# An audio layer with 32 routed experts: three sums in turn, deeper row buffers, and one chunk's row scatters placed in a later block

**Profile.** One profiled execution on the slowest core, in us unless ns is written; L12 is line 12 of the kernel. 1 busy time (PEld: TensorE's weight loads), 2 busy tenths in 40 slices (PEclk: granted clock), 3 DMA queues, 4 the chain that ended last, 5 costly groups with the idle time before them and its releaser, 6 DMA issues. The chain is left out here.

```text
span 1227.0 us, 14889 instructions
## 1 busy us (share of the span) xinstructions
PE 908.4 (74%) x4079; PEld 546.8 (45%) x4079; DVE 545.2 (44%) x1341; ACT 422.6 (34%) x1046; POOL 520.7 (42%) x398
## 2 busy tenths in 40 slices
PE   4899999999998399978560087478777777766771
PEld 3543344444333255545330065356555555555550
DVE  4756666556631538999770031023233333332330
ACT  2155555445544325332220032223333333333331
POOL 4220110100000434078777627236666666666663
PEclk9889899888878589585555588788999999999996
DMA  5343050130000100032333297547666766766776
GB/s 150 114 150 105 20 158 18 67 109 3 3 2 0 55 1 14 18 98 77 105 97 93 79 411 213 134 98 119 113 113 116 114 117 114 118 110 112 117 117 96
DMA packets 77493, 118.60 MB, mean 97 GB/s; under 512 B 13972, under 2 KB 61140, under 8 KB 75734
## 3 DMA queue, kind: packets, MB, share of 16 engines
q0 software_dynamic: 31392, 42.84, 21.2%
q1 hardware_dynamic: 44293, 61.44, 17.9%
q10 hardware_dynamic: 1728, 13.37, 2.9%
HBM read 63.87 MB, written 60.91 MB: 102 GB/s over the span
## 5 line engine op out<-in xcount | busy, mean ns | idle before, releaser
L857 DVE TENSOR_REDUCE a_mx<-a_mb 128x1 f32<-128x512 f32 x256 | 163.1, 685 | 111.1 <-PE a_mb L441 108.9
L1156 POOL DMA_INDIRECT moe_rows<-m_row,m_slot_i x160 | 173.6, 1085 | 76.0 <-issue 76.0
L1952 PE MATMUL e_gu<-e_w_all,e_xT 128*128 x648 | 174.8, 393 | 0.1
L2077 POOL DMA_INDIRECT moe_sum<-e_y,e_rows x81 | 125.7, 1551 | 92.1 <-DMA moe_sum<-e_y,e_rows 52.7
L685 ACT ACTIVATE a_probs<-a_tb 128x512 f32<-128x512 f32 x256 | 135.7, 591 | 84.0 <-PE a_tb L467 82.9
L2077 POOL DMA_INDIRECT out<-e_y,e_rows x81 | 125.9, 1554 | 89.0 <-ACT e_y L2049 57.5
L1941 PE MATMUL e_x<-m_cst,e_rows 128*128 128x128 f32 x324 | 69.9, 298 | 102.9 <-DMA e_rows<-moe_rows 102.3
L2037 ACT ACTIVATE e_silu<-e_gu 128x128 f32<-128x128 f32 x162 | 44.9, 277 | 249.9 <-PE e_gu L1952 249.9
L2141 DVE COPY e_xT<-e_x 128x256 f32<-128x256 f32 x162 | 68.8, 425 | 135.1 <-PE e_x L1941 134.4
L2147 DVE SCALAR_TENSOR_TENSOR e_hid<-e_gu,e_rows,e_silu 128x128 f32<-128x128 f32 x162 | 56.8, 351 | 143.9 <-ACT e_silu L2037 143.9
L1952 PEld LDWEIGHTS e_gu<-e_w_all,e_xT 128*128 128x128 f32 x648 | 112.8, 194 | 9.9 <-issue 0.6
(11 more groups left out here) (310 smaller groups left out, 1423.7 us busy)
## 6 DMA issues: line engine op xcount, KB each, us to landing
e_rows<-moe_rows SPq DMA_DIRECT2D x162, 146.0 KB, 2.5
e_w_all<-in_w_exp ACTq DMA_DIRECT2D x8, 1536.0 KB, 18.8
a_parts<-a_split SPq DMA_DIRECT2D x16, 512.0 KB, 3.0
a_q_op<-a_parts SPq DMA_DIRECT2D x96, 64.0 KB, 2.5
a_k_op<-a_parts SPq DMA_DIRECT2D x84, 64.0 KB, 2.3
moe_rows<-in_fill SPq DMA_DIRECT2D x33, 146.0 KB, 4.3
moe_rows<-m_row,m_slot_i POOLq DMA_INDIRECT x160, 2.8
out<-b_hs SPq DMA_DIRECT2D x5, 416.0 KB
```

What stands on the lines that cost most here:

```text
L857: V.tensor_reduce(mx[:, G % 2, e, pl, c:c + 1], mb[i % 3][:], AX_X, ALU.max).then_inc(m_freed, 1)
L1156: nc.gpsimd.indirect_dma_start(moe.rows[:], bass.IndirectOffsetOnAxis(ap=moe.slot_i[:, c % 2, b, k:k + 1], axis=0), moe.row[:, c % ROWBUF, ...
L1952: m = nc.tensor.matmul(ps_gu[n % 2][:, 0:2 * INNER], xT[:, n % 3, 128 * k:128 * k + 128], w_all[:, bass.ds(e, 1), 2 * INNER * k:2 * INNER ...
L2077: nc.gpsimd.indirect_dma_start((out, acc)[n % 2][:], bass.IndirectOffsetOnAxis(ap=rows[:, n % XBUF, C + E:C + E + 1].bitcast(I32), axis=0) ...
```

**Old kernel.**

| what | value |
|---|---|
| time, median of three runs | 1255.62 us (1245.62 to 1256.99) |
| the profiled execution's own time | 1228.85 us |
| its span | 1227.0 us |
| TensorE (PE) busy | 908.4 us, 74% of the span |
| VectorE (DVE) busy | 545.2 us, 44% |
| GpSimd (POOL) busy | 520.7 us, 42% |
| adds into the two sums (L2077) | 81 x 1551 ns and 81 x 1554 ns |
| final merge, `out<-moe_sum` | 4 transfers of 520 KB, 9.0 us to landing |
| chain that ended last, largest items | `DMA moe_sum<-e_y,e_rows` 15%, `DMA out<-e_y,e_rows` 5%, `DMA e_rows<-moe_rows` 4% |

**Computes.**

```python
h = tok(x)                       # attention with one general token: 513 tokens per batch entry
h = h + attn(layernorm(h))       # relative attention
x = layernorm(h)
topk_idx, topk_w = gate(x)       # 8 of 32 experts per token, through the 2 best of 4 groups
outs = einsum('eti,ehi->eth', silu(x @ gate_e) * (x @ up_e), down_e)
final = (gathered * topk_w[:, :, None]).sum(1)      # the token's 8 experts, weighed
h = h + final + mlp_shared(x)    # the shared expert sees every token
```

**Modification.** A third sum, `acc2`, is set to zero early in the attention's block, and the adds go to `out`, `acc` and `acc2` in turn. At the end `acc` is merged into `out`, then `acc2`. The row buffers grow from 8 to 12 and the result buffers from 4 to 6. The scatters of chunk 3 move into the expert block, ahead of those of chunk 4. The shared expert's first eight multiplications move from GpSimd to VectorE, where the choice of experts for chunk 4 and the ordering of the tiles now stand between multiplications, and TensorE's counterparts stand at earlier tiles (2, 4 and 6 in place of 4, 6 and 7), as does the filling of the spare rows, which follows them.

```diff
-XBUF, YBUF, PIECES = 8, 4, 4
+XBUF, YBUF, PIECES = 12, 6, 4
+SUMS = 3
...
+                sp.dma_start(moe.acc2[:], d["zero"]).then_inc(moe.filled, 16)
...
-                    if c > 0:
+                    if 0 < c < NCH - 1:
                         pool.wait_ge(x2_ready, c * B)
                         scatter_rows(nc, pool, moe, c - 1)
...
-        RANK_AT, COUNT_AT, ORDER_AT, BY_DVE = 4, 6, 7, 8
+        RANK_AT, COUNT_AT, ORDER_AT = 2, 4, 6
...
-                        sp.wait_ge(added[n % 2], 16 * ((n - XBUF) // 2 + 1))
+                        sp.wait_ge(added[n % SUMS], 16 * ((n - XBUF) // SUMS + 1))
...
-                for t in range(BY_DVE):
-                    pool.wait_ge(s_read, t + 1)
...
-                scatter_rows(nc, pool, moe, NCH - 1)
+                for c in (NCH - 2, NCH - 1):
+                    scatter_rows(nc, pool, moe, c)
...
-                    if n >= 2:
-                        pool.wait_ge(added[n % 2], 16 * (n // 2))
+                    if n >= SUMS:
+                        pool.wait_ge(added[n % SUMS], 16 * (n // SUMS))
                     nc.gpsimd.indirect_dma_start(
-                        (out, acc)[n % 2][:],
+                        (out, acc, acc2)[n % SUMS][:],
...
                 for i in range(PIECES):
                     nc.gpsimd.dma_start(piece(out, i), piece(acc, i), accum_op=ALU.add,
+                                         max_dma_last_dim=6656).then_inc(merged[i], 16)
+                for i in range(PIECES):
+                    pool.wait_ge(merged[i], 16)
+                    nc.gpsimd.dma_start(piece(out, i), piece(acc2, i), accum_op=ALU.add,
                                          max_dma_last_dim=6656).then_inc(stored, 16)
...
-                choose_experts(nc, dve, moe, NCH - 1, link)
-                weigh_experts(nc, dve, moe, NCH - 1, link)
-                find_slots(nc, dve, moe, NCH - 1, link, ps_rank)
-                count_tiles()
-                order_tiles()
-                for t in range(BY_DVE, TILES):
+                for t in range(TILES):
                     multiply_shared(t)
+                    if t == RANK_AT - 1:
+                        choose_experts(nc, dve, moe, NCH - 1, link)
+                    if t == RANK_AT + 1:
+                        weigh_experts(nc, dve, moe, NCH - 1, link)
+                        find_slots(nc, dve, moe, NCH - 1, link, ps_rank)
+                    if t == COUNT_AT + 1:
+                        count_tiles()
+                    if t == ORDER_AT + 1:
+                        order_tiles()
```

More of the change, by code:

```diff
@@ L1035, in __init__ @@
         self.acc = nc.dram_tensor("moe_sum", [TP + 128, C], F32).ap()
+        self.acc2 = nc.dram_tensor("moe_sum2", [TP + 128, C], F32).ap()
         self.loaded = sem("loaded")
@@ L1747, in experts @@
         cv, hc = moe.cv, moe.hc
-        acc, xt, shared_w = moe.acc, moe.xt, moe.shared_w
+        acc, acc2, xt, shared_w = moe.acc, moe.acc2, moe.xt, moe.shared_w
         w_all = sb("w_all", [128, E, WU])
@@ L1817, in experts @@
         y_ready = sem("y_ready")
-        added = [sem("added0"), sem("added1")]
+        added = [sem(f"added{i}") for i in range(SUMS)]
+        merged = [sem(f"merged{i}") for i in range(PIECES)]
         stored = sem("stored")
@@ L1860, in _ @@
                 sp.wait_ge(sched_ready, 1)
-                sp.wait_ge(moe.filled, 48)
+                sp.wait_ge(moe.filled, 64)
                 sp.wait_ge(spare_stored, 16 * E)
@@ L2047, in copy_out @@
                     if n >= YBUF:
-                        act.wait_ge(added[n % 2], 16 * ((n - YBUF) // 2 + 1))
+                        act.wait_ge(added[n % SUMS], 16 * ((n - YBUF) // SUMS + 1))
                     nc.scalar.activation(y[:, n % YBUF, :], ps_y[n % 2][:, 0:C], ACT.Copy).then_inc(y_ready, 1)
@@ L2071, in add_rows @@
                     if n == 0:
-                        pool.wait_ge(moe.filled, 48)
+                        pool.wait_ge(moe.filled, 64)
                         for i in range(2):
                             pool.wait_ge(s_stored[i], 16 * (TILES // 2))
-                    if n >= 2:
-                        pool.wait_ge(added[n % 2], 16 * (n // 2))
+                    if n >= SUMS:
+                        pool.wait_ge(added[n % SUMS], 16 * (n // SUMS))
                     nc.gpsimd.indirect_dma_start(
-                        (out, acc)[n % 2][:],
+                        (out, acc, acc2)[n % SUMS][:],
                         bass.IndirectOffsetOnAxis(ap=rows[:, n % XBUF, C + E:C + E + 1].bitcast(I32), axis=0),
-                        y[:, n % YBUF, :], None, compute_op=ALU.add).then_inc(added[n % 2], 16)
+                        y[:, n % YBUF, :], None, compute_op=ALU.add).then_inc(added[n % SUMS], 16)
                 for n in range(NT):
                     add_rows(n)
-                for i in range(2):
-                    pool.wait_ge(added[i], 16 * ((NT + 1 - i) // 2))
+                for i in range(SUMS):
+                    pool.wait_ge(added[i], 16 * ((NT + SUMS - 1 - i) // SUMS))
                 for i in range(PIECES):
                     nc.gpsimd.dma_start(piece(out, i), piece(acc, i), accum_op=ALU.add,
+                                         max_dma_last_dim=6656).then_inc(merged[i], 16)
+                for i in range(PIECES):
+                    pool.wait_ge(merged[i], 16)
+                    nc.gpsimd.dma_start(piece(out, i), piece(acc2, i), accum_op=ALU.add,
                                          max_dma_last_dim=6656).then_inc(stored, 16)
@@ L2125, in multiply_shared @@
                     dve.wait_ge(s_read, t + 1)
-                    dve.wait_ge(s_turned, t - 1)
+                    if t >= 2:
+                        dve.wait_ge(s_turned, t - 1)
                     V.tensor_tensor(s_h[:, t % 2, :], s_silu[:, t % 2, :], s_up[:, t % 2, :], ALU.mult).then_inc(s_made, 1)
-                choose_experts(nc, dve, moe, NCH - 1, link)
-                weigh_experts(nc, dve, moe, NCH - 1, link)
-                find_slots(nc, dve, moe, NCH - 1, link, ps_rank)
-                count_tiles()
-                order_tiles()
-                for t in range(BY_DVE, TILES):
-                    multiply_shared(t)
+                for t in range(TILES):
+                    multiply_shared(t)
+                    if t == RANK_AT - 1:
[7 more added lines that the diff above has]
+                        order_tiles()
                 def copy_rows(n):
@@ L2259 @@
            "one": _np.ones((128, 1)), "ones": _np.ones((128, CH)), "base": row(CAP * ex)}
+    a["zero"] = _np.zeros((TP + 128, C), f)
     a["fill"] = _np.zeros((128, XW), f)
```

**Outcome.** Run time went down by 8.1%.

The changed kernel takes 1149.35 us (median of four runs, 1134.29 to 1160.66) against 1250.62 us for the kernel before, run beside it (median of four, 1233.42 to 1256.99). The ratio is 0.9188, with a 95% interval of 0.8936 to 0.9441. Medians here are over all runs, while a ratio given with an interval compares only the quicker runs of each kernel, because runs of one kernel fall into a quicker and a slower group. The profiled execution of the changed kernel took 1143.56 us.

A forecast was written before the change was run, and what follows sets the result against it. Bounds: GpSimd's scatters closing the attention block, and the round trip of adds in the expert loop. 1255.6 - 30 (scatters, net) - 73 (loop) + 10 (second merge) gave about 1162 us, range 1125 to 1200.

The forecast's parts named there:

- The round trip as the limit of the loop: Expert loop: an add waits for the previous into its sum, 4.9 us per two tiles; three sums leave GpSimd's 1.85 us.
- The size of the loop's gain: Expert loop, 162 tiles: from 2.5 to 2.05 us a tile with imperfect overlap, 73 us gained.
- The fourth chunk's scatters: Close of the attention block: moving 32 scatters out frees 41 us; they then run beside the shared expert.
- What the shared expert gives back: Shared expert: TensorE waits for VectorE's sequence of eight multiplies and choice of experts; 10 us lost, net 30 us gained.
- The second merge: End of the kernel: a second merge behind the first, transfers landing in 9 us, adds about 10 us.
- Zeroing the third sum: Zeroing falls where DMA is idle; no time was added for it in the sum.
- The way to a slower kernel: Adds land proportionally slower, loop stays 2.5 us a tile, shared stage returns 41 us: about 1266 us; slower by over 1%: 0.03.

**Why the prediction came out right.**

**Main cause.** The kernel is faster chiefly because three adds, in place of two, are under way at once in the expert loop: from the first add to the first merge transfer it takes 312.7 us in place of 399.5 us. When the changed kernel, with its three sums and deep buffers, was made to wait for the add two before, that stretch went back to 398.7 us and the kernel to 1238.58 us. Two sums with the deep buffers took 399.0 us there, three sums with the old buffers 323.4 us.

**The round trip as the limit of the loop: right.** It was forecast that an add into a sum, 4.9 us behind the last one into the same sum, holds two tiles, and that a third sum lets GpSimd's 1.55 us of issue and 0.30 us of gap set the pace. The gap between adds after the change is 0.30 us in most places, the pace 1.85 us. The Trainium skill's page "Perfetto Trace Analysis" (section "DMA Instruction — SWDGE (GPSIMD)") says that such an instruction's interval ends when the descriptors are made, not when the data has moved. The trace agrees: an add's instruction takes 1.55 us, its landing 4.0 us from the instruction's start, and the wait goes by the landing.

**The size of the loop's gain: too small.** The prediction took 2.05 us a tile, 0.2 above GpSimd's floor of 1.85 us, for imperfect overlap, and so 73 us. Measured were 312.7 / 162 = 1.93 us and 86.8 us. This is the one term of the sum that was clearly mis-sized. The floor holds nearly everywhere: of 312.7 us GpSimd spends 251 issuing adds and 162 x 0.30 = 49 in the gaps between them, which leaves 13 us for every other wait. TensorE, whose 1.8 us a tile stood right beside that floor in the forecast, did not hold most of the loop up: in the median a result tile had been written 6.3 us before its add started. Landings rose only from 4.0 to 4.3 us (3.9 us with three sums and the old buffers), while the DMA share rose from 0.68 to 0.86 over the loop (0.85 had been forecast). With three adds under way, 5.6 us of issue (3 x 1.85) cover a landing of 4.3 us. The Trainium skill's page "Perfetto Trace Analysis" (section "What "DMA-bound" means") names an issuing engine that is filled with the making of descriptors as one kind of DMA bound; the loop after the change is of that kind, with GpSimd busy or in its fixed gap for 300 of 312.7 us.

**The fourth chunk's scatters: right.** 41 us were to be freed at the close of the attention block, and the block opened 38.6 us earlier, counted from the attention's first GpSimd operation. The scatters ahead of it ended 41.5 us earlier, as forecast; the 2.9 us between were lost from the last scatter to the opening, 8.5 us for 5.6 us, and their cause stays open. With the placement alone, two sums and the old buffers, the median was 1217.41 us against 1244.69 us, 27 us less, and the loop was as long as before, 401.3 us.

**What the shared expert gives back: right in size.** 10 us were estimated for TensorE's waits on VectorE; the stretch grew from 98.3 to 107.6 us. In the four other kernels that were run with the same code for it, it took 105.0 us each time, so 6.7 us is the better figure. In the trace after, VectorE's choice of experts stands between the second and the third multiplication, from 695.7 to 704.2 us, while TensorE has no product to turn; the next stores of shared results took 9.43 and 8.87 us in place of 7.87 and 8.02 us. How much falls to VectorE's order and how much to the slower stores was not tried, so the forecast's reason for the 10 us is not shown.

**The second merge: right.** 10 us were forecast, 9.9 us measured: from the first merge transfer to the end it took 26.0 us in place of 16.1 us. With three sums but only two adds under way it took 25.8 us, and with two sums 15.9 us.

**Zeroing the third sum: right.** It was put where the DMA engines had little to do (a share of 0.25 before, from 406 to 417 us, and none from there to 428 us; 0.70 from 428 to 440 us in the trace after, with the zeroing in it) and expected to cost nothing. From the attention's first GpSimd operation to ScalarE's last piece of work there it is 240.7 us before and 240.8 us after.

**The sum.** The forecast's terms come to -93 us, the stretches to -107 us, and the medians moved by 101 us. Nearly all of the 14 us between the first two lies in the loop.

**The way to a slower kernel: did not happen.** It was that landings grow in proportion to the adds under way, which would have kept the loop at 2.5 us a tile. They grew from 4.0 to 4.3 us.

**What to carry to other kernels.**

Where a chain of waits shows one kind of transfer again and again, each behind the last of its kind, count how many can be under way: the pace is the round trip divided by that number, down to the issuing engine's own time per transfer (here 4.8 us / 2 = 2.4 us, and then 1.85 us). Where transfers into one destination must wait for each other, one more destination is worth what lies between the two. Deeper buffers behind such a wait only move it: the engine that the profile names as waiting changes, and the time stays. Here they gave 10.7 us only once the third sum was there. A block that closes on the slowest engine's queue should not hold work that the next block can hide.

**What the runs showed of the hardware that was not expected.**

Accumulating transfers of 128 rows of 1 KB overlap nearly freely here: with a third one under way the rate went from one per 2.47 us to one per 1.93 us, and the median landing, counted from the start of the instruction, from 4.0 to 4.3 us. The Trainium skill's page "DMA: Bandwidth & Descriptors" (section "Anatomy of one DMA — SWDGE (gpsimd) path") gives a fit of 2.0 us plus the bytes over 436 GB/s; an estimate by it for such an add is 2.3 us, and the trace's 4.0 us decides.

The first stretch, the same code in all kernels, took 404.3 to 432.6 us from trace to trace, a spread as large as the whole placement is worth. It goes with the granted clock: on average 0.90, 0.85, 0.83 and 0.80 of full speed between 200 and 300 us in the traces in which it took 404, 423, 426 to 428 and 432 to 433 us. Stretches counted from a point behind it compare better than spans.
